# Two deformable-convolution layers: from two loops, one for each layer, to one sequence of sixteen tile visits

**Profile.** How to read it: one execution, slowest core, us unless ns; L and a number is a source line. 1 busy time by engine, 2 the same in 40 slices (tenths; PEclk the granted TensorE clock), 3 DMA queues, 4 the chain that set the end, 5 groups by cost and what they waited for, 6 DMA issues and landing times.

```text
span 609.3 us, 14684 instructions
## 1 busy us (share of the span) xinstructions
PE 513.5 (84%) x6118; PEld 362.2 (59%) x6118; DVE 373.3 (61%) x658; ACT 333.2 (55%) x525; POOL 0.7 (0%) x5
## 2 busy tenths in 40 slices
PE   4799999999884799999999976888888788788540
PEld 1388988999633566666666532656656565565420
DVE  5821006000335776677877665656788898888956
ACT  1253334333536966867677648686656565665422
POOL 0000000000000000000000000000000000000000
PEclk9999999999996899999999997789998998988865
DMA  8999983670000000000000000000001010110203
GB/s 345 355 326 420 419 326 139 259 293 0 2 2 0 2 3 2 1 3 2 3 2 1 3 1 2 2 1 2 3 1 37 35 71 35 38 70 23 83 34 138
DMA packets 13404, 53.07 MB, mean 87 GB/s; under 512 B 2200, under 2 KB 2584, under 8 KB 9248
## 3 DMA queue, kind: packets, MB, share of 16 engines
q1 hardware_dynamic: 13200, 52.07, 22.3%
q10 hardware_dynamic: 144, 0.13, 0.1%
HBM read 43.81 MB, written 8.39 MB: 86 GB/s over the span
## 4 chain that ended last, share of the span: by engine, by line
PE 59%; DVE 17%; ACT 8%; issue 7%; SPq 5%; DMA 3%; ACTq 0%; DVEq 0%
PE psum L792 10%; PE psum L807 9%; PE psum L670 8%; PE psum L681 8%; PE psum L763 8%; PE psum L832 5%; DVE st L1150 3%; DMA arena<-in_w 3%; PE psum L734 2%; ACT arena L399 2%; PE psum L610 2%; DVE x L1278 2%; SPq L298 2%; DVE arena L1250 2%; ACT arena L401 2%
## 5 line engine op out<-in xcount | busy, mean ns | idle before, releaser
L807 PEld LDWEIGHTS psum<-s_src,g_sb 128*64 128x64 f32 x2560 | 84.0, 144 | 33.7 <-issue 15.8
L410 ACT ACTIVATE s_src<-psum 128x1024 f32<-128x1024 f32 x64 | 65.3, 1021 | 68.6 <-PE psum L763 68.4
L420 ACT ACTIVATE g_sb<-psum 128x640 f32<-128x640 f32 x128 | 83.6, 702 | 21.6 <-PE psum L792 21.5
L792 PE MATMUL psum<-c2w,out 64*64 64x320 f32 x1024 | 92.8, 477 | 0.4
L807 PE MATMUL psum<-s_src,g_sb 128*64 128x64 f32 x2560 | 92.9, 230 | 0.0
L1150 DVE TENSOR_TENSOR st<-arena 128x576 f32<-128x576 f32 x128 | 90.9, 751 | 0.4 <-ACT arena L401 0.4
L763 PE MATMUL psum<-cst,st 128*128 128x128 f32 x512 | 72.6, 287 | 7.8 <-ACT s_src L410 7.8
L763 PEld LDWEIGHTS psum<-cst,st 128*128 128x128 f32 x512 | 57.5, 145 | 36.2 <-issue 34.5
L356 ACT ACTIVATE s_src<-psum,b 128x128 f32<-128x128 f32 x128 | 36.6, 368 | 68.3 <-PE psum L670 68.3
L1080 DVE SCALAR_TENSOR_TENSOR st<-psum,st 128x256 f32<-128x256 f32 x16 | 7.7, 484 | 89.3 <-PE psum L681 88.8
L670 PEld LDWEIGHTS psum<-st,arena 128*128 128x128 f32 x512 | 59.4, 192 | 1.6 <-DMA arena<-in_w 0.7
(11 more groups left out here) (137 smaller groups left out, 563.0 us busy)
## 6 DMA issues: line engine op xcount, KB each, us to landing
arena<-in_w SPq DMA_DIRECT2D x32, 1024.0 KB, 10.3
x<-in_x SPq DMA_DIRECT2D x16, 512.0 KB, 10.0
out_y<-x SPq DMA_DIRECT2D x16, 512.0 KB, 3.0
c2w<-in_c2w SPq DMA_DIRECT2D x1, 640.0 KB, 15.3
cst<-in_consts SPq DMA_DIRECT2D x1, 324.0 KB, 15.5
offw<-in_offw SPq DMA_DIRECT2D x2, 144.0 KB, 14.3
c3w<-in_c3w SPq DMA_DIRECT2D x2, 128.0 KB, 14.2
c1w<-in_c1w ACTq DMA_DIRECT2D x1, 128.0 KB, 4.2
```

The lines of the kernel that those rows point to most:

```text
L410: act.activation(s_src[:, n % 2, 0:8, :].rearrange("p c n -> p (c n)"), pair(0).rearrange("p b n -> p (b n)"), ACT.Copy).then_inc(L.s_read ...
L420: act.activation(g_sb[:, n % 2, i], pair((3, 6)[i])[:, :, 0:GW], ACT.Copy).then_inc(L.g_ready, 1)
L792: ins = mm(bank[(3, 6)[i] + h][tap * CB:(tap + 1) * CB, 0:GW], out1[r, c:c + PIX], c2w[r, L.n, tap, :], start=True, stop=True)
L807: ins = mm(bank[5][h * CB:(h + 1) * CB, c:c + PIX], g_sb[:, n % 2, i, h, j * CB:(j + 1) * CB], s_src[:, n % 2, chunk, i * PIX:(i + 1) * PI ...
```

**Timings so far.**

| | before |
|---|---|
| time, median of 3 runs | 610.92 us (610.57 to 613.45) |
| the profiled execution's own time | 611.15 us |
| its span, granted clock | 609.3 us, 0.93 |
| TensorE busy (matmul) | 513.5 us, 84% |
| VectorE busy | 373.3 us, 61% |
| ScalarE busy | 333.2 us, 55% |
| GpSimd busy | 0.7 us |

**Task.**

```python
def mixture(x, ...):                     # layers 1 and 2, per image
    x_norm = layernorm(x.mean(axis=(2, 3))) * gamma + beta
    combine = top2_softmax(x_norm @ wg.T + bg)                    # 8 experts
    h = silu(einsum('bd,ehd->beh', x_norm, w1) + b1)              # hidden 1024
    ffn_out = einsum('bed,be->bd', einsum('beh,edh->bed', h, w2) + b2, combine)
    return x + ffn_out[:, :, None, None]

def bottleneck(x, norm, ...):            # layers 3 (batch norm) and 4 (group norm, 32 groups)
    out = relu(norm(conv1x1(x, w1)))                              # 256 -> 64 channels
    om = conv3x3(out, w_off, pad=1) + b_off                       # 64 -> 27
    off_x, off_y, mask = om[:, :9], om[:, 9:18], sigmoid(om[:, 18:])
    sampled = bilinear_sample(out, grid_y + off_y, grid_x + off_x) * mask   # 9 taps
    out = einsum('bckhw,ock->bohw', sampled, w2)                  # 64 -> 64
    out = relu(norm(out))
    out = norm(conv1x1(out, w3))                                  # 64 -> 256
    return relu(out + x)
```

**Modification.** Both layers share one list `VISITS` of 16 tile visits: first tiles 0 to 4 of the first conv layer, then in turns tile 0, 1, 2 of the second and 5, 6, 7 of the first, then tiles 3 to 7 of the second. The 64 steps run through this list without a break. The offset convolution is made tile by tile: one visit of 8 images of each half, two visits ahead, with the quads of a tile on the four groups of 32 output rows, so each matmul has at most 128 columns where it had up to 512, and there are four times as many. Turning, sigmoid, distances and hats go by visit, too. All 9 chunks of a turned sampling matrix are copied by one ScalarE instruction (before: 8 by ScalarE, the ninth by VectorE). Small copies of the group statistics move from VectorE to ScalarE; square roots and divisions of the group norms become a power of -0.5 on GpSimd. The first visit needs only one tile of `out1`, so its add and relu go by tile. In the diff `S_OM`, `R_F`, `R_G`, `R_Z` are places in PSUM and SBUF, `C_POS` a table of source minus grid positions; the bodies of helpers that only changed their semaphores are left out.

```diff
--- before.py
+++ after.py
@@ -29,8 +29,14 @@
 TILES = HALF // TILE_IMGS
 N = TILE_IMGS * PIX
 QUADS = 4
-STEPS_L = TILES * QUADS
 CHUNKS = 9
+
+
+VISITS = [(0, t) for t in range(5)]
+for _t in range(3):
+    VISITS += [(1, _t), (0, 5 + _t)]
+VISITS += [(1, t) for t in range(3, TILES)]
+STEPS = len(VISITS) * QUADS
 PAIRS = B // 2
...
 
-        n_hat = 2 * (PAIRS // 4) * HAT
-        hats = arena[:, 0:4 * n_hat].rearrange("p (u c a k s) -> p u c a k s", u=4, c=2, a=PAIRS // 4, k=TAPS)
+        n_hat = 2 * QUADS * 2 * HAT
+        hats = arena[:, 0:4 * n_hat].rearrange("p (r h q c k s) -> p r h q c k s", r=4, h=2, q=QUADS, c=2, k=TAPS)
         rest = arena[:, 4 * n_hat:]
         zc = rest[:, 0:8 * N].rearrange("p (t m n) -> p t m n", t=2, m=2)
-        om_sb = rest[:, 8 * N:10 * N].rearrange("p (r n) -> p r n", r=2)
-        om_t = rest[:, 10 * N:12 * N].rearrange("p (r a c) -> p r a c", r=2, c=OMP)
-        zsq = rest[:, 12 * N:14 * N]
+        zsq = rest[:, 8 * N:12 * N].rearrange("p (m n) -> p m n", m=2)
+        om_sb = rest[:, 12 * N:13 * N].rearrange("p (r h n) -> p r h n", r=2, h=2)
+        om_t = rest[:, 13 * N:14 * N].rearrange("p (r h q c) -> p r h q c", r=2, h=2, q=QUADS)
+        xc1 = rest[:, 14 * N:15 * N]
 
         h_t = s_src[:, :, :, :].rearrange("p a j n -> p (a j n)")[:, 0:2 * HID].rearrange(
             "p (a t b) -> p a t b", a=2, t=HT)
...
@@ -270,9 +277,13 @@
 
             return psum[:, b:b + 2, :]
 
-        def before(n, first):
-
-            return min(TILES, max(0, (n - first + QUADS - 1) // QUADS))
+        def tile_of(v, l):
+
+            return VISITS[v][1] if 0 <= v < len(VISITS) and VISITS[v][0] == l else None
+
+        def passed(n, l, lag, q):
+
+            return sum((v + lag) * QUADS + q < n for v in range(len(VISITS)) if VISITS[v][0] == l)
 
 
...
@@ -314,6 +325,45 @@
         def _(po):
 
             po.memset(c3m[:], 0.0).then_inc(zeroed, 1)
+            step = Steps(po, pool_step)
+
+            def root(v, r, n):
+
+                return po.tensor_tensor(r, v, cst[:, C_ROOT:C_ROOT + 1].broadcast_to([P, n]), ALU.pow)
+
+            def root1(t):
+                po.wait_ge(LB.f_ve, t + 1)
+                root(small[:, R_F + 3, 0:8], small[:, R_F + 4, 0:8], 8).then_inc(LB.f_sd, 1)
+
+            def root2(t):
+                po.wait_ge(LB.g_ve, t + 1)
+                root(small[:, R_G + 3, 0:8], small[:, R_G + 4, 0:8], 8).then_inc(LB.g_sd, 1)
+
...
+            po.wait_ge(LB.z_ve, TILES)
...
+            def out1_relu(t):
+                act.wait_ge(c1_sum, t + 1)
+                act.activation(out1[:, t * N:(t + 1) * N], out1[:, t * N:(t + 1) * N], ACT.Relu, bias=bn[:, 24:25],
+                               scale=bn[:, 20:21]).then_inc(LA.out1_ready, 1)
+
+            eps = cst[:, C_EPS:C_EPS + 1]
+
+            def om_evac(w, b=3):
+
+                act.wait_ge(off_done, w + 1)
+                if w >= 2:
+                    act.wait_ge(om_t_done, w - 1)
+                for h in range(2):
+                    ins = act.activation(om_sb[:, w % 2, h], bank[b + h][:, 0:P], ACT.Identity,
+                                         bias=offb[:, VISITS[w][0], h:h + 1])
+                ins.then_inc(om_ready, 1)
+
+            def om_copy(w):
+
+                act.wait_ge(om_t_done, w + 1)
+                if w >= 2:
+                    act.wait_ge(d_ready, w - 1)
+                act.activation(om_t[:, w % 2].rearrange("p h q c -> p (h q c)"), bank[2][:, S_OM:S_OM + 2 * P],
+                               ACT.Copy).then_inc(om_t_ready, 1)
+
+            def sigmoid(w):
+                act.wait_ge(om_t_ready, w + 1)
+                if w >= 2:
+                    act.wait_ge(masked, w - 1)
+                act.activation(mask[:, w % 2], om_t[:, w % 2, :, :, 2 * TAPS:3 * TAPS].rearrange("p h q c -> p (h q) c"),
+                               ACT.Sigmoid).then_inc(mask_ready, 1)
+
...
+            def evac_s(n):
+
                 if n >= 2:
-                    act.wait_ge(L.f_done, n - 1)
-                elif L.gn:
-                    act.wait_ge(LA.f_done, STEPS_L)
-                act.activation(s_src[:, n % 2, 0:8, :].rearrange("p c n -> p (c n)"),
-                               pair(0).rearrange("p b n -> p (b n)"), ACT.Copy).then_inc(L.s_ready, 1)
-
...
+            for n in range(STEPS):
+                v, q = n // QUADS, n % QUADS
+                a1, a2, a3 = (tile_of(v - i, 0) for i in (1, 2, 3))
+                u1, u2, u3, u4 = (tile_of(v - i, 1) for i in (1, 2, 3, 4))
+
+                if q == 0 and a1 is not None:
+                    norm2(a1, n)
+                if q == 0 and a2 is not None:
+                    c1_copy(a2, n)
+                if q == 2 and v + 2 < len(VISITS):
+                    om_evac(v + 2)
+
+                if n + 1 < STEPS:
+                    act.wait_ge(t_done, n + 2)
+                if q == 0 and u1 is not None:
+                    mu2(u1)
+                if q == 1 and u1 is not None:
+                    variance2(u1)
+                if q == 1 and a2 is not None:
+                    mu1(a2)
+                if q == 2 and u1 is not None:
+                    mean3(u1)
+                if q == 3 and u2 is not None:
+                    variance3(u2)
+                if q == 3 and a2 is not None:
+                    variance1(a2)
+                if q == 3 and v + 2 < len(VISITS):
+                    om_copy(v + 2)
+                if n + 1 < STEPS:
+                    evac_s(n + 1)
+                    evac_g(n + 1, 0)
+                    evac_g(n + 1, 1)
+                if n % 2 == 0 and 2 + n // 2 < TILES:
+                    out1_relu(2 + n // 2)
+                if q == 0:
+                    if a3 is not None:
+                        relu1(a3)
+                    if u1 is not None:
+                        square2(u1)
+                    if u2 is not None:
+                        square3(u2, 1)
+                    if 2 <= v + 1 < len(VISITS):
+                        distances(v + 1)
+                if q == 1:
+                    if a1 is not None:
+                        relu_x(LA, a1, 0)
+                    if u1 is not None:
+                        relu2(u1, n)
+                    if 2 <= v + 1 < len(VISITS):
+                        hat(v + 1)
+                    if a2 is not None:
+                        square1(a2)
+                if q == 2:
+                    if a1 is not None:
+                        relu_x(LA, a1, 1)
+                    if u4 is not None:
+                        relu_x(LB, u4, 1)
+                    if u3 is not None:
+                        relu_x(LB, u3, 0)
+                if q == 3:
+                    if v + 2 < len(VISITS):
+                        sigmoid(v + 2)
...
-            def off_conv(L, g, between={}):
-
-
-                pe.wait_ge(L.out1_ready, 4 * g + 4)
-                if L.gn and g == 0:
-                    pe.wait_ge(LA.g_ready, 2 * STEPS_L)
-                if L.gn and g == 1:
-                    pe.wait_ge(LB.c1_ready, TILES)
-                    pe.wait_ge(LA.r_ready, 2 * TILES - 1)
+            def off_conv(w, b=3):
+
+
+                l, t = VISITS[w]
+                pe.wait_ge((LA, LB)[l].out1_ready, t + 1)
                 order = [4, 0, 1, 2, 3, 5, 6, 7, 8]
-                for i, k in enumerate(order):
-                    for other in between.get(i, []):
-                        other()
+                for k in order:
                     dy, dx = k // 3 - 1, k % 3 - 1
                     y0, y1 = max(0, -dy), min(IMG_H, IMG_H - dy)
                     x0, x1 = max(0, -dx), min(IMG_W, IMG_W - dx)
-                    for t4 in range(4):
+                    for q in range(QUADS):
                         for h in range(2):
-                            r, c = slice(h * CB, (h + 1) * CB), (4 * g + t4) * N
-                            src = out1[r, c:c + N].rearrange("p (i a b) -> p i a b", i=TILE_IMGS, a=IMG_H)
-                            dst = bank[(3, 6)[g] + h][t4 * OMP:(t4 + 1) * OMP, :].rearrange(
-                                "p (i a b) -> p i a b", i=TILE_IMGS, a=IMG_H)
-                            ins = mm(dst[:, :, y0:y1, x0:x1], offw[r, L.n, k, :], src[:, :, y0 + dy:y1 + dy, x0 + dx:x1 + dx],
+                            r, c = slice(h * CB, (h + 1) * CB), t * N + q * P
+                            src = out1[r, c:c + P].rearrange("p (i a b) -> p i a b", i=2, a=IMG_H)
+                            dst = bank[b + h][q * OMP:(q + 1) * OMP, 0:P].rearrange("p (i a b) -> p i a b", i=2, a=IMG_H)
+                            ins = mm(dst[:, :, y0:y1, x0:x1], offw[r, l, k, :], src[:, :, y0 + dy:y1 + dy, x0 + dx:x1 + dx],
                                      start=k == order[0], stop=k == order[-1])
-                ins.then_inc(L.off_done, 1)
...
+            def om_turn(w):
+
+                pe.wait_ge(om_ready, w + 1)
...
-                        elif L.gn:
```

(266 more changed lines are left out.)

666 lines of the change are left out of this document (182 added, 484 removed).

**Effect.** Change in run time: +2.7%.

The change made the kernel slower: 628.32 us (median of 4 runs, 625.43 to 631.42) against 610.75 us, a ratio of 1.0274 with a 95% interval of 1.0235 to 1.0313. The profiled execution took 631.42 us, its span is 629.6 us. The forecast was 586 us, within 562 to 608.

A forecast was written before the change was run, and what follows sets the result against it. It took TensorE to bound first-layer visits and three nearly full engines the second's; 182 us to the first sums, 363 of visits and 45 of end gave 590, or 576 with cheaper small matmuls; forecast 586, range 562 to 608.

The forecast's parts named there:

- The hand-over goes: Between the two conv layers: the 55 us without sums, in which the engines wait for one another, is removed.
- The first lead: Before the first sums: one tile's offsets instead of eight cut 34 us to some 17, so sums start at 182 us.
- The offset convolution costs 4 us a visit: Inside the visits: 144 matmul records at 33 ns each, up to 4.7 us a visit, taken as 4.
- A first-layer visit takes 22.6 us: First conv layer: 18.6 us of TensorE matmuls a tile plus 4 of offset convolution; the first visit some 18.
- A second-layer visit takes 24 us: Second conv layer: some 24 us a visit, with VectorE, ScalarE and TensorE all nearly full.
- The end stays as before: From the start of the last sums to the kernel's end: 45 us, unchanged.
- The strongest way to the other side: In the visits: small matmuls cost 4.7 us, engines wait each step, visits take 25.5 us, total 628; slower had chance 0.10.

**Why the prediction was wrong.**

The forecast was 586 us, by a sum over the visits of TensorE's own work; measured were 628.3 us, against 610.75 before. The main cause of the loss is the power of -0.5 that the change put on GpSimd for the group norms' roots. It takes 1.6 to 6.0 us (24 times, 73.2 us), and it lies in the chain variance, root, scaling, relu, sum, statistic, which VectorE, ScalarE and TensorE work off in their fixed orders. With nothing but this operation exchanged for a multiplication on the same engine (which leaves the roots out of the computation) the changed kernel took 592.5 us instead of 628.3: 36 us, twice what the change lost. Without the powers the kernel is then 3% faster than the kernel before (ratio 0.9707, 0.9666 to 0.9747), which still computes its roots. VectorE's waits for GpSimd's result between 200 and 575 us fell from 30.7 to 10.0 us, and two more in the end from 6.95 and 6.91 to 1.99 and 1.70.

Point by point:

- **The hand-over goes.** Right. The first layer's last tile with the wait for the second layer took 56.5 us before, where the tiles ahead of it took some 19. Nothing of that wait stays as a gap; sums run through from 189.6 to 574.8 us.
- **The first lead (from the offset convolution's start to the first sums) shrinks from 34 to 17 us.** The direction was right, the size not: sums started at 189.6 us, not 182. From 165 to 189.6 us the granted clock was 0.67 on average, and the products took 2.41 us for 1.24 at full clock. The lead took 24.6 us.
- **The offset convolution costs 4 us a visit, by 33 ns for each of 144 records.** Wrong size: in a first-layer visit at full clock the 144 records took 2.05 us, 14 ns each. The 33 ns came from the sums, whose rate was taken as a floor of issue. This term alone was 2 us a visit too high; the four undisturbed visits rose by 2.7 us in all, from 18.9 on average before to 21.6.
- **A first-layer visit takes 22.6 us.** Nearly right for the four after the first one (21.4 to 21.7 us, TensorE full). Wrong for the three in turns with the second layer's: 26.2, 33.2 and 30.5 us. This is the step that failed most, by 22 us. They were priced by TensorE's sum alone, though they also carry the group-norm work of the second layer's tile just before them, with its chain of waits. With the multiplication in place of the power they took 23.9, 27.1 and 27.0 us. And the order of visits costs something: with all first-layer tiles ahead of all second-layer ones the kernel took 615.2 us, 13 less, and its visits 11 less.
- **A second-layer visit takes 24 us, as all three engines are nearly full.** The number nearly held (171.8 us for seven, 24.5 each, against 157.9 before the change), the reason didn't. In a long one of 27.6 us TensorE was 85% busy, VectorE 70%, ScalarE 60%: it is bound by waits between the engines, not by any engine's sum. A shorter one of 23.9 us had TensorE 98% busy, but at a granted clock of 0.90, with VectorE at 52%. Without the power the seven took 23.3 on average.
- **The end stays as before (45 us from the last sums on).** Wrong: the last visit and the end together took 74.7 us, 8 over what the forecast had for them (about 67). Two 32-wide powers of 5.4 us stand in it in full view, each with VectorE idle for 6.9 us; with the multiplication the last visit and the end took 56.6 us.
- **The power itself.** The prediction had no term for it. It was put at nothing without a reason. GpSimd was idle before (0.7 us busy), and the trace of before had no row for this operation; the forecast should have widened for that. The Trainium skill ("GPSIMD Engine Reference", Key points) says that VectorE is about twice as fast at elementwise work. For plain operations 32 elements wide the trace shows less of a gap (0.24 us for a multiplication on GpSimd, 0.19 on VectorE); for the power, which took 5.4 us at the same width, the measurement decides.
- **The strongest way to the other side** was put at 628 us, the time measured, but by small matmuls of 4.7 us a visit and three nearly full engines that wait for one another in each step. The engines did wait for one another, but the small matmuls took 2.05 us and in the long visits no engine was full. That the number agrees is luck.

What else was tried. TensorE's waits for VectorE's sums are a second large cost: with the statistics' matmuls on constants (and thus left out) the kernel took 597.2 us, with both edits 571.7, 57 of the 67 us that the two save alone. By their length they don't explain the loss, though: the kernel before had 27 us of them between 200 and 575 us, the changed one 20.5, and with the multiplication there were still 21.1. What the same edit would save in the kernel before wasn't measured. Merging the copy of the ninth transpose into ScalarE's one copy isn't a cause either: split again, the kernel took 633.3 us. And the old way with the roots isn't free in the new order: with square roots on ScalarE it took 618.6 us, because each visit now has a sigmoid: for sigmoids and roots the function table was loaded 26 times (1.28 us each), against once in the changed kernel.

Part of the 36 us goes with the clock. By span and mean granted clock (0.920, 0.930 and 0.956), TensorE's clock was at 1.2 GHz for about 101 us in the changed kernel, 85 before, 52 with the multiplication. From the first sums to those of the last tile the multiplication took 20.3 us off: 12.7 us are TensorE's busy time for the same matmuls (332.7 to 320.0 us, granted clock 0.94 to 0.98), 7.6 its idle time. That the shorter waits gave the clock back is argued and not shown: no run kept the waits and changed the clock. Nor was it tested whether the changed values that the later matmuls then worked on play a part.

**What to carry to other kernels.**

When work moves to an idle engine, the question is not whether that engine has time but how long one operation takes and what stands behind it: 73 us of powers on an engine that was 86% idle cost the kernel 36 us. A stretch in which several engines pass small results to one another in a fixed order has to be priced by that chain too, not by the fullest engine alone; the sign of it in the long visits here was that no engine was full and TensorE's granted clock was below 1. And when two jobs with different function tables are moved into the same visit, count the switches before putting either on ScalarE.

**What was new about the hardware.**

- A power by GpSimd's elementwise instruction took 1.64 to 2.20 us for 128 x 8 elements and 5.4 to 6.0 for 128 x 32. A multiplication of the same shapes took 0.20 to 0.81 us (median 0.24).
- 144 offset matmuls of up to 128 columns, on eight tiles of 64 x 32 of the array, took 2.05 us at full clock, 14 ns each; their starts, from 235.5 to 237.3 us, were about 13 ns apart. The Trainium skill ("TensorE: Matmul & The Clock Gate", Wait — 56ns, not 53.3ns?) says that matmuls never start less than about 25 ns apart; by that 144 would take 3.6 us, so for matmuls side by side on the array the measurement decides.
